# The quantised perceptron of a decoder as one stage: peaks spread by a transposition, products from the first rounded group on, four stores

## What was changed

The five blocks become one, and the store joins it. The sums of the last layer norm move from GpSimd to VectorE, and the transposes of the weights are issued between the steps of that norm. Each maximum is copied over 128 columns, transposed by TensorE and reduced again, in place of GpSimd's reduction over the partitions. The first group of tokens is scaled, clipped and rounded by VectorE; the others are scaled by ScalarE, clipped by VectorE and rounded by GpSimd beside the products. Of the six tiles of a group, two are joined by GpSimd from a copy that ScalarE makes. The products up turn over four pairs of banks instead of three. Hidden values are scaled, clipped and rounded in pairs of tiles, the third pair being rounded by ScalarE; rounded values have two buffers, each group has its own pair of output banks, and its addition stands behind the rounding of the next group. Each group is stored by itself. Loops are unrolled. The two clip factors are loaded with the weights, and their sigmoid is taken in an earlier stage.

The diff, cut to the new text (declarations of small buffers and counters left out; the old blocks, all of which go, stand above):

```diff
@@ class Norm
-    def sum_halves(self, pool, g):
-        pool.wait_ge(self.ns.normed, self.first)
+    def sum_halves(self, eng, g, ops=None):
+        eng.wait_ge(self.ns.normed, self.first)
         x = self.of(self.src, g)
-        self.nc.gpsimd.tensor_tensor(self.sq[:, g, 0], x[:, 0], x[:, 1], ALU.add).then_inc(self.ns.summed, 1)
+        (ops or self.nc.gpsimd).tensor_tensor(self.sq[:, g, 0], x[:, 0], x[:, 1], ALU.add).then_inc(self.ns.summed, 1)
...
@@ offset_factors, ScalarE's program (an earlier stage)
+            act.wait_ge(quant.loaded.sem, quant.loaded.n)
+            nc.scalar.activation(quant.clip_sig[:], quant.clips[:], ACT.Sigmoid).then_inc(quant.clips_ready, 1)
...
@@ quantised: the five blocks give way to one
+PAIRS = NT_ // 2
+PAIR_ROWS = [P, P, REST]
+POOL_TILES, DVE_TILES = (1, 3), (0, 2, 4, 5)
+def quantised(nc, psum, const, quant, hT, accT, tail, out):
     tiles, first = INTER_TILES, INTER_FIRST
     qb, wscale = quant.rounded, quant.scale
+    LAST = GROUPS - 1
+    turns = [(p, m, c, rows) for p in range(3) for m, rows in tiles for c in range(C)]
+    parts = (range(0, 14), range(14, 26), range(26, len(turns)))
     with Scope(nc, "quant") as s:
         wgT = s.sb("wgT", [P, C, INTER], BF16)
         wuT = s.sb("wuT", [P, C, INTER], BF16)
         wdT = s.sb("wdT", [P, NT_, D], BF16)
+        xf = s.sb("xf", [P, C, TOK])
         xq = s.sb("xq", [P, C, TOK], BF16)
         h = s.sb("h", [P, NT_, TOK])
+        hq = s.sb("hq", [P, 2, NT_, G], BF16)
+        gates = s.sb("gates", [P, 4, G])
+        ups = s.sb("ups", [P, len(POOL_TILES), G])
+        wide = s.sb("wide", [P, 2, P])
...
         both = s.sb("both", [P, 2 * NT_])
         outs = s.sb("outs", [P, C])
...
+        block = s.block()
...
+        def earlier(g, m, by):
+            k = g * NT_ + m - by
+            return (k // NT_, k % NT_) if k >= 0 else None
+        def joined_after(g, m):
+            if m in POOL_TILES:
+                return pool_joined.after(At(g), POOL_TILES.index(m))
+            return joined.after(At(g), DVE_TILES.index(m))
+        def up_read_after(g, m):
+            if m in POOL_TILES:
+                return up_taken.after(At(g), POOL_TILES.index(m))
+            return joined.after(At(g), DVE_TILES.index(m))
+        def pair(x, p, *at):
+            return x[(slice(0, PAIR_ROWS[p]),) + at + (slice(2 * p, 2 * p + 2),)]
+        @block.sync
+        def _(sp):
+            for g in range(GROUPS):
+                sp.wait_ge(*added.after(At(g)))
+                stored.inc(sp.dma_start(out.rearrange("(c p) t -> p c t", p=P)[:, :, tokens(g)], accT[:, :, tokens(g)]), 16)
+            sp.wait_ge(stored.sem, stored.n)
+        @block.tensor
+        def _(pe):
+            up_made.start(pe)
+            down_used.start(pe)
+            def turn(some):
+                for k in some:
+                    p, m, c, rows = turns[k]
+                    if k >= 7:
+                        pe.wait_ge(taken.sem, k - 6)
+                    dst = psum[:, k % 7, :].bitcast(BF16)
                     if p < 2:
                         mm = nc.tensor.transpose(dst[:, 0:rows], qb[0:rows, p, m * D + c * P:m * D + (c + 1) * P], const["identb"][0:rows, 0:rows])
                     else:
                         mm = nc.tensor.transpose(dst[0:rows, 0:P], qb[:, 2, c * INTER + first[m]:c * INTER + first[m] + rows], const["identb"][:])
+                    turned.inc(mm)
+            def spread_peaks(found, at, k):
+                pe.wait_ge(found.sem, at)
+                spread.inc(nc.tensor.transpose(psum[:, 7, k * P:(k + 1) * P], wide[:, k], const["ident"][:]))
+            def up(g, m, rows):
+                b = (g * NT_ + m) % 4
+                before = earlier(g, m, 4)
+                for k, wT in enumerate((wgT, wuT)):
+                    if before:
+                        pe.wait_ge(*(up_read_after(*before) if k else gated.after(At(before[0]), before[1])))
+                    for c in range(C):
+                        mm = nc.tensor.matmul(psum[0:rows, 2 * b + k, 0:G], wT[:, c, first[m]:first[m] + rows], xq[:, c, tokens(g)], start=c == 0, stop=c == C - 1)
+                    mm.then_inc(up_made.sem, 1)
+            def down(g, p):
+                pe.wait_ge(*(h_rounded.after(At(g), p) if p < PAIRS - 1 else h_rounded_last.after(At(g))))
+                rows = PAIR_ROWS[p]
+                for m in (2 * p, 2 * p + 1):
+                    for c in range(C):
+                        mm = nc.tensor.matmul(psum[:, 2 * g + c, 0:G], wdT[0:rows, m, c * P:(c + 1) * P], hq[0:rows, g % 2, m], start=m == 0, stop=m == NT_ - 1)
+                mm.then_inc(down_used.sem, 1)
+            turn(parts[0])
+            tail.average(pe, LAST, 7)
+            turn(parts[1])
+            tail.variance(pe, LAST, 7)
+            turn(parts[2])
+            spread_peaks(x_found, X_FOUND, 0)
+            pe.wait_ge(taken.sem, len(turns))
+            for g in range(GROUPS):
+                pe.wait_ge(*(later_rounded.after(At(g - 1)) if g else first_rounded.after(At(0))))
+                for m, rows in tiles:
+                    up(g, m, rows)
+            spread_peaks(h_found, H_FOUND, 1)
+            for g in range(GROUPS):
+                for p in range(PAIRS):
+                    down(g, p)
         @block.scalar
         def _(act):
+            x_scaled.start(act)
+            gated.start(act)
+            h_scaled.start(act)
+            up_taken.start(act)
+            h_rounded_last.start(act)
+            def take(some):
+                for k in some:
+                    p, m, c, rows = turns[k]
+                    act.wait_ge(turned.sem, k + 1)
+                    src = psum[:, k % 7, :].bitcast(BF16)
+                    if p < 2:
+                        taken.inc(nc.scalar.copy((wgT, wuT)[p][:, c, first[m]:first[m] + rows], src[:, 0:rows]))
+                    else:
+                        taken.inc(nc.scalar.copy(wdT[0:rows, m, c * P:(c + 1) * P], src[0:rows, 0:P]))
+            def scale_tokens(g):
+                nc.scalar.activation(xf[:, :, tokens(g)], hT[:, :, tokens(g)], ACT.Identity, bias=const["round"][:, 0:1], scale=sc[:, 3:4]).then_inc(x_scaled.sem, 1)
+            def gate(g, m, rows):
+                k = g * NT_ + m
+                act.wait_ge(*up_made.after(At(g), 2 * m))
+                before = earlier(g, m, 4)
+                if before:
+                    act.wait_ge(*joined_after(*before))
+                nc.scalar.activation(gates[0:rows, k % 4], psum[0:rows, 2 * (k % 4), 0:G], ACT.Silu, scale=both[0:rows, m:m + 1]).then_inc(gated.sem, 1)
+            def take_up(g, m):
+                k = g * NT_ + m
+                act.wait_ge(*up_made.after(At(g), 2 * m + 1))
+                act.wait_ge(*pool_joined.after(At(g - 1), POOL_TILES.index(m)))
+                nc.scalar.activation(ups[:, POOL_TILES.index(m)], psum[:, 2 * (k % 4) + 1, 0:G], ACT.Copy, scale=both[:, NT_ + m:NT_ + m + 1]).then_inc(up_taken.sem, 1)
+            def scale_hidden(g, p):
+                x = pair(h, p)[:, :, tokens(g)]
+                nc.scalar.activation(x, x, ACT.Identity, bias=const["round"][0:PAIR_ROWS[p], 0:1], scale=sc[0:PAIR_ROWS[p], 7:8]).then_inc(h_scaled.sem, 1)
+            def round_hidden(g, p):
+                act.wait_ge(*h_clipped.after(At(g), p))
+                act.wait_ge(*down_used.after(At(g - 2), p))
+                nc.scalar.activation(pair(hq[:, g % 2], p), pair(h, p)[:, :, tokens(g)], ACT.Identity, bias=nrnd[0:PAIR_ROWS[p], 0:1]).then_inc(h_rounded_last.sem, 1)
+            take(parts[0])
+            tail.square(act, LAST)
+            take(parts[1])
+            tail.invert_root(act, LAST, 7)
+            take(parts[2])
+            nc.scalar.preload_act_table(ACT.Silu)
+            act.wait_ge(x_scales.sem, X_SCALES)
+            scale_tokens(1)
+            for g in range(GROUPS):
                 for m, rows in tiles:
+                    gate(g, m, rows)
+                    if m in POOL_TILES:
+                        take_up(g, m)
+                    if m == 1 and g + 2 < GROUPS:
+                        scale_tokens(g + 2)
+            act.wait_ge(h_scales.sem, H_SCALES)
+            scale_hidden(0, 0)
+            for g in range(GROUPS):
+                scale_hidden(g, 1)
+                scale_hidden(g, 2)
+                if g + 1 < GROUPS:
+                    scale_hidden(g + 1, 0)
+                round_hidden(g, 2)
         @block.vector
         def _(dve):
+            for x in (x_clipped, first_rounded, joined, h_clipped, h_rounded, added):
+                x.start(dve)
+            def link(chain, ins):
+                dve.wait_ge(chain.sem, chain.inc(ins))
+            tt, ts, red = nc.vector.tensor_tensor, nc.vector.tensor_scalar, nc.vector.tensor_reduce
+            def largest_token(g):
+                dve.wait_ge(*tail.ready(g))
```

(201 more changed lines are left out.)

47 lines of the change are left out of this document (13 added, 34 removed).

## The program it belongs to

```
act_fq(v, clip) = clip8(round(v / s)) * s,  s = sigmoid(clip) * max|v| / 127   # one maximum over the whole tensor
weight_fq(w)    = the same with one s per row of w, and no clip factor
x  = act_fq(layernorm(x), clip_x)
h  = silu(x @ weight_fq(w_gate).T) * (x @ weight_fq(w_up).T)
y  = act_fq(h, clip_down) @ weight_fq(w_down).T ;  out = x_before + y
```

## Baseline

| | |
|---|---|
| median of 3 executions | 1974.88 us (1974.15 to 1981.74) |
| the profiled execution: its own time, its span | 1984.91 us, 1983.1 us |
| mean granted TensorE clock | 0.929 of full speed |
| TensorE busy, VectorE busy (whole span) | 88%, 45% |
| the changed stage, from the last addition of the attention to the end | 1880.4 to 1983.1 us |

### One profiled run, no edit

One profiled execution on the slowest core, in us unless ns is written; L12 is line 12 of the kernel. 1 busy time (PEld: TensorE's weight loads), 2 busy tenths in 40 slices (PEclk: granted clock), 3 DMA queues, 4 the chain that ended last, 5 costly groups with the idle time before them and its releaser, 6 DMA issues. The chain is left out here.

```text
span 1983.1 us, 34449 instructions
## 1 busy us (share of the span) xinstructions
PE 1749.5 (88%) x13416; PEld 1145.0 (58%) x13416; DVE 892.7 (45%) x1464; ACT 857.9 (43%) x1777; POOL 403.2 (20%) x346
## 2 busy tenths in 40 slices
PE   7899999889899999999787999999787887899853
PEld 3455555544456665656554999994345665566520
DVE  4555556241455555555332211112644453565475
ACT  4343434323455554555321222222446775455443
POOL 0011212161100000000135300006135665111110
PEclk8999999889899998999878999999798998999877
DMA  6000000100200000000114999973295320100000
GB/s 229 1 1 1 1 1 1 33 15 0 74 17 17 9 17 16 17 9 1 45 41 160 314 328 329 324 253 94 58 239 133 83 66 17 25 15 2 1 0 37
DMA packets 147098, 150.07 MB, mean 76 GB/s; under 512 B 69712, under 2 KB 133904, under 8 KB 146944
## 3 DMA queue, kind: packets, MB, share of 16 engines
q1 hardware_dynamic: 143728, 139.82, 23.4%
q0 software_dynamic: 3216, 8.11, 1.4%
HBM read 120.39 MB, written 27.53 MB: 75 GB/s over the span
## 5 line engine op out<-in xcount | busy, mean ns | idle before, releaser
L1049 DVE TENSOR_REDUCE x_negmax<-psum 112x2 f32<-112x878 f32 x128 | 131.2, 1066 | 91.7 <-PE psum L878 91.7
L891 PEld LDWEIGHTS psum<-ident,x_probs 112*125 112x125 f32 (+1 forms) x1024 | 119.1, 170 | 76.5 <-issue 48.2
L891 PE MATMUL psum<-ident,x_probs 112*125 112x112 f32 (+1 forms) x1024 | 141.6, 277 | 15.9 <-DVE x_turned L1055 15.6
L988 ACT ACTIVATE x_probs<-psum,x_negmax 112x439 f32<-112x439 f32 x256 | 146.5, 629 | 16.8 <-DVE x_negmax L1049 16.8
L2103 DVE TENSOR_TENSOR masked<-masked 128x512 f32<-128x512 f32 x70 | 49.5, 707 | 208.4 <-ACT masked L2086 208.4
L2056 PE MATMUL psum<-experts_xb,experts_up 128*128 128x128 f32 x1120 | 133.1, 278 | 6.5 <-DMA experts_down<-in_moe_down 6.5
L2056 PEld LDWEIGHTS psum<-experts_xb,experts_up 128*128 128x128 f32 x1120 | 132.8, 195 | 8.7 <-DMA experts_down<-in_moe_down 6.9
L994 ACT COPY x_turned<-psum 125x448 f32<-125x448 f32 x128 | 68.0, 531 | 148.0 <-PE psum L891 147.1
L2064 PE MATMUL psum<-experts_down,masked 128*128 128x256 f32 x560 | 126.7, 379 | 0.2 <-DVE masked L2103 0.2
L1348 PE MATMUL psum<-fold_full,hT 128*112 128x512 f32 x256 | 113.8, 597 | 1.3 <-DVE fold_part L1626 1.3
L2064 PEld LDWEIGHTS psum<-experts_down,masked 128*128 128x128 f32 x560 | 103.6, 190 | 13.1 <-issue 0.4
(11 more groups left out here) (314 smaller groups left out, 3450.2 us busy)
## 6 DMA issues: line engine op xcount, KB each, us to landing
experts_up<-in_moe_up SPq DMA_DIRECT2D x35, 1024.0 KB, 5.9
experts_down<-in_moe_down SPq DMA_DIRECT2D x35, 1024.0 KB, 8.3
offset_rows<-prep_rows SPq DMA_DIRECT2D x16, 784.0 KB, 6.3
a_factor<-offset_rows SPq DMA_DIRECT2D x16, 784.0 KB, 5.4
x_ctx<-in_ctxT SPq DMA_DIRECT2D x16, 375.0 KB, 3.1
slots_x<-zeros SPq DMA_DIRECT2D x1, 4480.0 KB, 21.0
experts_rows<-slots_x SPq DMA_DIRECT2D x35, 128.0 KB, 3.1
slots_y<-experts_result SPq DMA_DIRECT2D x35, 128.0 KB, 3.4
```

The lines of the kernel that those rows point to most:

```text
L891: mm = nc.tensor.transpose(psum[0:CHUNK_ROWS[c], 4 + i % 2, k * T:(k + 1) * T], probs[:, n % 2, slot_of_head(HG * g + k), c * CHUNK:c * CH ...
L988: nc.scalar.activation(probs[:, n % 2, slot], psum[0:T, slot % 4, 0:KEYS], ACT.Exp, bias=negmax[:, n % 2, slot:slot + 1]).then_inc(exped.s ...
L1049: nc.vector.tensor_reduce(negmax[:, n % 2, 2 * pair:2 * pair + 2], psum[0:T, b:b + 2, 0:KEYS], X, ALU.max, negate=True).then_inc(maxed.sem, 1)
```

## On the chip

Run time went down by 1.5%.

The changed kernel took 1953.07 us (median of 4, 1947.11 to 1954.17); the kernel before took 1977.91 us beside it (median of 4, 1974.15 to 1981.74). The ratio on record is 0.9849, 95% interval 0.9818 to 0.9879: faster by 1.5%. The two medians alone give 0.9874, 24.8 us or 1.3%, which lies inside that interval.

The account below looks back on a forecast made before the run. The prediction took the last stage, 103 us of phases strictly one after another, to set the end. Savings of 9, 4.5, 6, 7.5 and 3 us sum to 30 us, so 1945 us, range 1937 to 1955.

Parts of the forecast that it names:

- First product: Start of the last stage: transposes during the normalisation and only the first group rounded before products start; 9 us saved.
- Products up: Products up in the last stage: VectorE, the limit, does less; 7 us a group, 28.5 in all, 4.5 us saved.
- Second maximum: Last reduction to first scaling of hidden values: 8.1 us with two barriers becomes about 2; 6 us saved.
- Products down: Products down: two buffers, pairs of tiles and an addition one group behind give 21 us, not 28.7; 7.5 saved.
- Store: End of the program: storing a quarter takes 3.5 us where storing everything took 6.2; 3 us saved.
- The other side: Products up: GpSimd's share stretches beside busy VectorE, a group costs 16 us, not 7; ends near 1981; chance of slower 0.02.

## Review

### Why the prediction was right on the whole and wrong in one term

The forecast was a gain of 30 us, to 1945 us (1937 to 1955), as the sum of five terms. The stage gained 29.0 us in the traces and the median was 1953.07 us. That the sum came so near is in part luck: the term of the products up was 4.3 us too large, the four others together 3.4 us too small.

**The main cause.** The last stage was a row of phases that waited for one another, and the change took waits out of four of them (in the products down some of VectorE's work as well): 10.2 us ahead of the first product up, 6.4 us at the second maximum, 9.0 us in the products down and 3.3 us at the store. TensorE makes as many products as before: the 48 products down took 17.8 us of busy time in a stretch of 28.7 us before and 11.9 us in 19.7 us after, at a granted clock of 0.72 and 0.87, well below the stretch both times.

**First product (forecast 9 us, measured 10.2).** The step was right: the products waited for the rounding of all tokens, and now wait for one group. With all groups again rounded ahead of the products this part took 24.5 us in place of 16.1, so against that order the early start is worth 8.3 us. How much of the 10.2 us it makes is not shown: in that run GpSimd rounded three groups in 7.6 us, and in the kernel before it rounded two in 4.9 us. The rows do show where the 10.2 us lie. The norm and the largest values of the partitions took 12.4 us before and 12.2 after (the forecast had 14), so the move of the norm's sums and the transposes beside them changed next to nothing in all; from there to the first product it was 14.0 us and is 3.9 (forecast 3). The barriers, the spread of the maximum, the transposes and the roundings share that gain and were not tried apart.

**Products up (forecast 4.5 us, measured 0.2): the step that failed.** The forecast counted the work of each engine in a group, found VectorE with 6.5 us to be the longest, and wrote 7 us for each of the four groups, 28.5 us in all; the stretch took 32.9 us. It had VectorE's work about right (6.1 us busy in the second group) and left out what VectorE waits for. From the first product to the second group's first join were 11.9 us; from there the first joins of the next groups came 7.93 and 7.40 us apart, and the last group took 5.68 us.

The middle groups are held by a loop over two engines. VectorE clips the next group; GpSimd rounds it in 2.45 us and, taking its work in order, makes its joins of the present group only then; VectorE's first reduction waits for the first of those joins (1.13 us) and stands idle 1.71 us. With the rounding on VectorE the stretch took 31.4 us in place of 32.9; with all clips and roundings ahead of it, 27.8 us and 5.60 us a group from the second on.

Against 7 us a group, though, the two middle groups are only 1.3 us over, which the last group gives back; the 4.4 us by which the stretch exceeds the forecast are those of the first group with its start (11.9 us in place of 7.5). From its first join to that of the next group it took 10.1 us, and still 9.2 us with no rounding beside it, where the kernel before took 8.6 us. VectorE stood idle in it for 2.95 us until products came and for 1.11 us until a gate came. TensorE ran its first products at 0.37 us each, half the rate of the 0.19 us that it reached 5.6 us later; the granted clock was 0.50 over those 5.6 us and 1.00 over the next 6.3 us, 1.2 GHz at first and then 2.4 GHz. In the kernel before the same rise came 2.9 us after the first product. No run had the clock up from the first product on, so that the clock makes the first group long is read from these rows and not shown by a run.

**Second maximum (forecast 6 us, measured 6.4).** The size was right; of its cause the forecast named two barriers and not GpSimd's late start. In the kernel before with only this reduction replaced by copy, transposition and reduction, the stretch went from 8.1 to 3.1 us with all barriers kept. GpSimd's reduction took 0.38 us but started 5.7 us after GpSimd had reached its change of configuration; the last 1.3 us (3.1 to 1.75) are left for the barriers and for one small operation (0.23 us) that the changed kernel makes beside the scaling, which were not tried apart. The Trainium skill, "GPSIMD Engine Reference", section "4.1 Engine selection", gives a reduction along the partitions to GpSimd; here the measurement decides otherwise for 128 values.

**Products down (forecast 7.5 us, measured 9.0).** Right, and a little too small. The lag of the addition, which now comes one group later, and the pairs of tiles pay together. With the addition put back behind its own group and everything else as changed, the stretch took 27.5 us in place of 19.7, with 28.7 before. That does not make the lag worth 7.8 us by itself: in the kernel before VectorE stood idle only 0.73 us ahead of each addition, in the run without the lag 2.2 to 2.5 us, where the addition comes behind ScalarE's rounding of a whole pair (1.04 us). And VectorE's work was 21.8 us before, more than the whole stretch takes now; pairs of tiles, with the third pair rounded by ScalarE, made it 16.7 us. ScalarE has 16.4 us of work in the 19.7 us: neither waits long for TensorE any more (VectorE 0.91 us ahead of the last addition).

**Store (forecast 3 us, measured 3.3).** The last quarter leaves 3.16 us behind the last addition, the whole took 6.45 us. This was read from the two traces and not tried apart.

**The other side.** The forecast's way to a slower kernel was that GpSimd's work beside a busy VectorE would stretch until a group costs 16 us. GpSimd's roundings took 2.45 us in the products up and 2.46 us before, its joins 1.13 us: nothing stretched there. GpSimd did hold the group up, by the order of its queue.

**Why 1953 us and not 1945 us.** The sum was off by 1 us. The start was a median of three runs, 1974.88 us, and four runs gave 1977.91; and the part ahead of the stage, nearly the same work in all six traces (the changed kernels also load the two clip factors there and take their sigmoid, 0.2 us), ended anywhere from 1870.9 to 1881.3 us. The 4.2 us between the 29.0 us of the stage and the 24.8 us between the medians lie within that spread. What makes that part vary by 10 us is not known.

### What to carry to other kernels

To size a stage shared by several engines, do not stop at the busiest engine: write down each engine's queue in order and follow one item round it, since an operation for the next group that stands ahead of one for this group puts its whole time into the loop. Size the first item by itself: here it took 10.1 us where the next took 7.9, while TensorE's clock was still at its lower level. An addition that waits for the end of a chain over three engines can be issued one group later; without that, four groups took 7.8 us more here, in a kernel that had also halved VectorE's instructions. A forecast for a stage of some 100 us in a kernel of 2 ms is checked in the stretches of the trace, because the rest varies by more than the terms.

### What the runs showed of the hardware

- GpSimd's reduction over the partitions, 0.38 us long, started 5.7 us after its change of configuration in one place. In the other place, the first maximum, the change was at 1887.1 us and the reduction at 1893.1 us, with the wait for the operand beside it. A copy, a transposition and a reduction on VectorE and TensorE did the same in 1.0 us of busy time.
- VectorE's rounding of 896 columns took 1.47 us beside a join on GpSimd and 0.63 us without one. The Trainium skill, "GPSIMD Engine Reference", section "8. Key points", says that the two engines share interfaces to the on-chip memory and get in each other's way when VectorE runs in a two-port mode or has two inputs there; the trace agrees for this pair, and gives 0.84 us for it; in which mode VectorE ran, no row shows. GpSimd's own join kept its 1.13 us. It does not happen at every meeting: with all groups rounded ahead, two clips on VectorE ran beside GpSimd's rounding, and one took 1.21 us, the other 0.62 us.
- In the kernel before, the products down took 1.2 us longer once the wait ahead of them was 5 us shorter: the granted clock over them was 0.59 in place of 0.72. That is one trace of each; that the shorter wait did it is not shown.
